# A decoder layer on one core: the weight preparation moves from the first stage to the third, and two kinds of transposes move from TensorE to the DMA

## The chip, the core and the metric

The kernel runs on one core of a Trainium2 chip. A core has TensorE (PE, matrix products), VectorE (DVE), ScalarE (ACT), GpSimd (POOL) and SyncE (SP, which here only issues transfers), each with its own instruction stream that runs in order; they meet at semaphores. Sixteen DMA engines carry the transfers. The metric is the device time of one execution in microseconds, the median of three runs.

## The reference

Three sub-layers on x of shape 2 x 2048 x 512, each followed by a residual sum and a layer norm.

1. Tree attention, causal, 16 heads. Each token has five sigmoids per head, and the similarity of two tokens is a sum of products of agreements along the tree:

```python
paths = sigmoid(x @ Wp + bp)                      # 16 heads x 5
agree = pq * pk + (1 - pq) * (1 - pk)
sim = cumprod(agree, -1).sum(-1) / 5
attn = softmax(where(causal, -inf, sim))
x = layernorm(x + (attn @ (x @ Wv)) @ Wo)
```

2. Cross attention of x to 77 context rows, with a mask: `q, k, v` projections with biases, softmax over 77, output projection.

3. A gated feed-forward of inner width 2048 with ternary weights and rounded activations:

```python
wq = clip(round(w * scale), -1, 1) / scale        # scale = 1 / mean(|w|), of w_gate, w_up, w_down
y = bitlinear(silu(bitlinear(x, w_gate)) * bitlinear(x, w_up), w_down)
```

## The kernel before

It has four stages, each a block of code with a common start and end for all engines, ahead of them a small block that makes constants and one (`cross_keys_values`) that makes the keys and values of the 77 context rows.

**Features (`features_and_values`).** x is taken in 8 chunks of 512 tokens, that is 32 tiles of 128, batches in turn. Per tile PE transposes x (`turn`, L390) and multiplies it with `w_vz`, the values' and the paths' weights side by side (`project`, L400, in two halves of 296 columns). ACT and DVE copy the results out. Per chunk ACT takes a tanh, and DVE builds 32 products per head and token, which it splits in two float16 halves (`parts`, L619 and L620): the similarity is then one dot product of such features. PE transposes `parts` (`turn_features`, L444), ACT copies that to `featT` (L523), SP stores values and features to HBM (`v_d`, `feat_d`). Between the tiles the same stage prepares the three feed-forward weights: POOL loads a weight once, in four pieces of 128 x 2048 (`natural`), DVE sums magnitudes (L569), a product with ones totals them, ACT rounds (L490), DVE clips to -1, 0, 1 in bfloat16 (L587, L588), PE transposes (L414), ACT copies out (L497).

**Tree attention.** 8 items of four heads. SP loads keys, queries and values of an item from HBM in four chunks, after the block has begun for item 0, and in advance for the others.

**Cross attention.** 8 units of 512 tokens. Its order is one written list of jobs, the `course`: every engine walks the same list and does its own part of each job. `("load", u)` is SP's: four things of unit u, among them `tree_ctxT` (L960) and in four transfers `tree_inverse` (L964). `("scale", u)` is DVE's: it multiplies the two (L972), and PE's `out` of unit u reads the product. Of unit u the PE part runs out, turn, query 0 to 3, scores, softT, weigh, out2. In a steady phase the list has, at the place in question:

```python
jobs += [("exp", u, 2), ("invert", u, 2), ("scores", u, 3), ("query", u + 1, 0), ("query", u + 1, 1),
         ("load", u + 2), ("scale", u + 2), ("query", u + 1, 2), ("exp", u, 3), ("softT", u, 2),
         ("invert", u, 3), ("query", u + 1, 3), ("weigh", u, 2), ("cap", u + 2), ("bias", u + 1)]
```

SP's part of `("load", u)` waits for `("out", u - 1, 3)` and `("cap", u - 1)` on DVE, which free the buffers. SP has nothing else in a phase but the one `store`.

**Feed-forward.** 32 tiles of 128 tokens with the ternary weights held in SBUF; activations are transposed by the DMA (`xqT`, `hqT`).

## Time and profile before

| | us |
|---|---|
| median of 3 runs (1707.23 to 1712.35) | 1709.02 |
| profiled execution, its own time | 1709.75 |
| its span | 1707.9 |
| PE busy | 1575.5 (92%) |
| DVE busy | 1370.1 (80%) |
| ACT busy | 973.5 (57%) |
| POOL busy | 301.0 (18%) |

The span runs from the first to the last instruction; all windows below are counted from its start. Stages by the first product of each on PE: features from 26, tree attention from 248, cross attention from 842, feed-forward from 1358. A share of busy time says which engine may bound a stage, not which does: that is read from what each waits for.

### The profile page before, as it was taken

How to read it: one execution, taken by the hardware profiler on the slowest of the kernel's cores; microseconds unless marked ns; L12 is line 12 of the kernel's file. 1: busy time of each engine (PE TensorE's matmuls, PEld its weight loads, DVE VectorE, ACT ScalarE, POOL GpSimd, SP SyncE). 2: the span in 40 equal slices, each digit the busy share in tenths (PEclk: the TensorE clock that was granted, in tenths of full speed). 3: DMA queues.
4: the chain of work that ended last, by engine and by line, in shares of the span. 5: the costliest groups of instructions: out<-in, count | busy, mean ns of one | idle time of the engine just before them, and what ended most of it. 6: DMA issues, size and time to landing. Idle time of an engine off the chain costs nothing. (4 is left out here: it accounts for less than half of the span.)

```text
span 1707.9 us, 39315 instructions
## 1 busy us (share of the span) xinstructions
PE 1575.5 (92%) x16254; PEld 845.5 (50%) x16254; DVE 1370.1 (80%) x1556; ACT 973.5 (57%) x1166; POOL 301.0 (18%) x324
## 2 busy tenths in 40 slices
PE   7988849999999999999879999999999699999997
PEld 5766624444444444444335555555555344444443
DVE  2876538999999999999747778778777499999995
ACT  1555538999999999999413333323323345555442
POOL 3113000000000000000012132133222123344444
PEclk9999969999999999999889999999998899999999
DMA  7466465516334254442122302321300255444443
GB/s 244 151 182 204 123 154 144 110 46 138 77 85 107 54 133 109 109 96 65 37 79 79 103 26 78 103 65 49 93 26 1 81 96 118 111 111 116 113 111 81
DMA packets 213371, 171.00 MB, mean 100 GB/s; under 512 B 100043, under 2 KB 173771, under 8 KB 213221
## 3 DMA queue, kind: packets, MB, share of 16 engines
q1 hardware_dynamic: 209381, 156.23, 35.5%
q0 software_dynamic: 3840, 12.59, 2.5%
q8 instruction: 117, 1.92, 0.5%
q14 instruction: 33, 0.27, 0.1%
HBM read 105.33 MB, written 42.47 MB: 87 GB/s over the span
## 5 line engine op out<-in xcount | busy, mean ns | idle before, releaser
L871 ACT ACTIVATE probs<-psum 128x1024 f32<-128x1024 f32 (+3 forms) x640 | 532.3, 914 | 55.9 <-PE psum L809 31.5
L914 DVE TENSOR_TENSOR sums<-sums,probs 128x2048 f32<-128x2048 f32 (+2 forms) x224 | 414.6, 1851 | 20.3 <-ACT probs L871 1.1
L805 PE MATMUL psum<-queryT,keyT 128*32 128x512 f16 (+3 forms) x5120 | 339.6, 349 | 24.9 <-DMA value<-v_d 15.1
L821 PE MATMUL psum<-probs,value 128*32 128x512 f32 (+3 forms) x2560 | 297.3, 529 | 17.4 <-ACT numer L877 15.2
L805 PEld LDWEIGHTS psum<-queryT,keyT 128*32 128x32 f16 x5120 | 151.3, 97 | 221.6 <-issue 103.8
L1508 PE MATMUL psum<-ternaryT,xqT 128*128 128x512 bf16 x1024 | 227.7, 381 | 15.2 <-DMA xqT<-xq 12.3
L1539 ACT ACTIVATE hid<-psum,undo 128x512 f32<-128x512 f32 x128 | 87.4, 684 | 156.6 <-PE psum L1508 156.6
L1508 PEld LDWEIGHTS psum<-ternaryT,xqT 128*128 128x128 bf16 x1024 | 100.3, 98 | 138.2 <-DMA xqT<-xq 13.2
L1266 POOL TENSOR_TENSOR rstd<-moments,eps 128x4 f32<-128x4 f32 x16 | 3.2, 198 | 822.7 <-DVE moments L1324 822.7
L400 PE MATMUL psum<-w_vz,xT 128*128 128x296 f32 x512 | 134.0, 415 | 6.0 <-ACT xT L478 6.0
L914 DVE TENSOR_TENSOR sums<-probs 128x2048 f32<-128x2048 f32 (+1 forms) x48 | 105.7, 2202 | 24.2 <-ACT probs L871 24.1
L1168 PE MATMUL psum<-xw_o,cT 128*128 128x512 f32 x256 | 121.8, 620 | 0.7 <-ACT cT L1248 0.7
L1516 PE MATMUL psum<-ternaryT,hqT 128*128 128x512 bf16 x512 | 117.4, 383 | 4.3 <-DMA hqT<-hq 4.3
L1168 PE MATMUL psum<-xw_o,tree_ctxT 128*128 128x512 f32 x256 | 117.5, 610 | 2.3 <-PEq L660 2.3
L1202 PE MATMUL psum<-resT,xw_q 128*128 128x512 f32 x256 | 115.6, 606 | 0.7 <-ACT resT L1241 0.7
L1280 POOL TENSOR_TENSOR soft<-soft,inv 128x1232 f32<-128x1232 f32 x32 | 72.7, 2273 | 244.8 <-DVE inv L1359 244.8
L400 PEld LDWEIGHTS psum<-w_vz,xT 128*128 128x128 f32 x512 | 94.9, 190 | 34.5 <-ACT xT L478 7.9
L809 PE MATMUL psum<-identity,causal 128*32 128x128 f16 x2048 | 110.1, 220 | 0.8 <-issue 0.8
L821 PEld LDWEIGHTS psum<-probs,value 128*32 128x32 f32 x2560 | 78.4, 110 | 62.3 <-ACT probs L871 21.9
L1633 DVE SCALAR_TENSOR_TENSOR hid<-psum,undo,hid 128x512 f32<-128x512 f32 x128 | 95.5, 746 | 15.3 <-PE psum L1508 11.9
L1246 ACT ACTIVATE softT<-psum 77x2048 f32<-77x2048 f32 x32 | 59.8, 1868 | 82.9 <-PE psum L1212 82.8
L1234 ACT ACTIVATE soft<-soft 128x1232 f32<-128x1232 f32 x32 | 39.3, 1228 | 98.4 <-DVE soft L1352 98.4
(117 smaller groups left out, 2030.6 us busy)
## 6 DMA issues: line engine op xcount, KB each, us to landing
keyT<-feat_d SPq DMA_DIRECT2D x128, 128.0 KB, 3.0
queryT<-feat_d SPq DMA_DIRECT2D x64, 256.0 KB, 4.7
xs<-in_x SPq DMA_DIRECT2D x8, 1024.0 KB, 6.2
v_d<-vs SPq DMA_DIRECT2D x32, 256.0 KB, 6.2
feat_d<-featT SPq DMA_DIRECT2D x8, 1024.0 KB, 4.4
value<-v_d SPq DMA_DIRECT2D x32, 256.0 KB, 5.9
ctxT_d<-numer SPq DMA_DIRECT2D x32, 256.0 KB
tree_ctxT<-ctxT_d SPq DMA_DIRECT2D x8, 1024.0 KB, 5.7
```

The lines of the kernel that those rows point to most:

```text
L400: last = nc.tensor.matmul(bank[VZ[t % 2][half]][:, 0:HALF], xT[b][:, t, d, :], w_vz[:, d, half * HALF:(half + 1) * HALF], start=(d == 0), ...
L805: last = nc.tensor.matmul(to[k:k + 32, e, q0:CH], keyT[:, kt // NT, h, keys:keys + 32], queryT[:, qc, h, q0:CH], start=True, stop=not diag ...
L809: last = nc.tensor.matmul(to[k:k + 32, e, q0:q0 + P], core.causal[:, k:k + 32], core.identity16[:], start=False, stop=True)
L821: last = nc.tensor.matmul(psum[32 * h:32 * h + 32, NUM, q0:CH], value[:, kt // NT, kt % NT, 32 * h:32 * h + 32], probs[n % RING][:, h, q0:CH],
L871: nc.scalar.activation(probs[n % RING][:, 2 * u:2 * u + 2, q0:CH], places(n, u)[:, :, q0:CH], ACT.Exp, scale=1.0 / DEPTH).then_inc(exped.s ...
L914: nc.vector.tensor_tensor(into[:, :, q0:CH], other[:, :, q0:CH], tile[:, :, q0:CH], ALU.add)\
L1168: last = nc.tensor.matmul(out, of[:, d, t * P:(t + 1) * P], w[:, d, :], start=(d == 0), stop=(d == ND - 1))
L1202: last = nc.tensor.matmul(bank(k), wq[:, d, t * P:(t + 1) * P], xT[:, d, :], start=(d == 0), stop=(d == ND - 1))
L1508: last = nc.tensor.matmul(psum[:, banks[c % len(banks)], :], xqT[n % 2][:, d, :], w[:, d, c * CH:(c + 1) * CH], start=(d == 0), stop=(d == ...
L1516: last = nc.tensor.matmul(psum[:, DOWN[n % 2], :], hqT[n % 2][:, c, :], downT[:, c, :], start=(c == 0), stop=(c == NI - 1))
L1539: nc.scalar.activation(hid[n % 2][:, c * CH:(c + 1) * CH], psum[:, GATE[c % 2], :], ACT.Silu, scale=undo[n % U][:, 0:1]).then_inc(silu_don ...
L1633: nc.vector.scalar_tensor_tensor(out=part, in0=psum[:, UP[c], :], scalar=undo[n % U][:, 1:2], in1=part, op0=ALU.mult, op1=ALU.mult).then_i ...
```

## The change

- Features: the 8 chunks go straight, batch 0 first, with no loop. PE's part is only turn and project. The features are transposed by the DMA (four transfers of 128 x 1024 float16 a chunk, issued by SP). The context keys and values come after the last tile instead of before the first. The first loads are issued in the constants' block. From chunk 4 on SP also loads a chunk of item 0 of the tree attention, into buffers that now live through both stages.
- The weights' preparation is in the cross attention. Each weight is fetched twice (once to sum, once to round) in 8 pieces of 128 x 1024 with two buffers, by SP. In all 49 short lists of jobs (`weight_jobs`) are put behind the jobs `query`, `bias` and `norm1` of the course. A ternary piece is transposed by the DMA.
- The feed-forward keeps two of its x2 tiles more in the buffer of `tree_inverse`; the rest of it and the tree attention's steps are as they were.

```diff
-            def turn_features(k, b, i, tiles):
-                for t in tiles:
-                    pe.wait_ge(f_kept.sem, f_kept.part(k, t - 1))
-                    for g in range(H // 2):
-                        r = t * H + 2 * g
-                        last = nc.tensor.transpose(bank[FT[t % 2]].bitcast(F16)[:, g * P:(g + 1) * P],
...
+            def store_features(k):
+                b, i = divmod(k, PER_BATCH)
+                sp.wait_ge(split, k + 1)
+                sp.sem_inc(turning, 1)
+                after(sp, core.f_stored[k % 2], FS * (k // 2))
+                for t in range(NT):
+                    sp.dma_start_transpose(featT[k % 2][:, :, t * P:(t + 1) * P],
+                                           parts[k % 2][:, t * H:(t + 1) * H].rearrange("p h s f -> p (h s f)"))\
+                      .then_inc(f_turned[k % 2], 16)
+                sp.wait_ge(f_turned[k % 2], 16 * NT * (k // 2 + 1))
...
+            load_x(1)
+            load_kv()
+            for k in range(CHUNKS):
+                if k + 2 < CHUNKS:
+                    sp.wait_ge(x_turned, NT * (k + 1))
+                    load_x(k + 2)
+                if k:
+                    store_features(k - 1)
+                store_v(k)
+                if k >= PER_BATCH:
+                    c = k - PER_BATCH
+                    stored_chunks(core, sp, c)
+                    load_item(core, sp, 0, c)
+            store_features(CHUNKS - 1)
...
+            pe.wait_ge(tile_loaded[0], 16)
+            turn(0)
+            pe.wait_ge(w_loaded, 48)
+            for g in range(TILES):
+                k, t = divmod(g, NT)
+                if g + 1 < TILES:
+                    turn(g + 1)
+                project(g)
+            context_keys()
+            context_values()
...
+            fetches = [("fetch", n, s, again) for n in range(len(weights)) for again in range(2) for s in range(PARTS)]
+            yield fetches[:2]
+            for r, (_, n, s, again) in enumerate(fetches):
+                jobs = [("ternary" if again else "sum", n, s)] + fetches[r + 2:r + 3]
+                if (s, again) == (PARTS - 1, 0):
+                    jobs.append(("total", n))
+                if r + 1 < len(fetches) and fetches[r + 1][3]:
+                    jobs.append(("round",) + fetches[r + 1][1:3])
+                yield jobs
...
+        SPOTS = ("query", "bias", "norm1")
+        course = with_weights(start() + [job for u in range(UNITS - 2) for job in phase(u)] + close(UNITS - 1))
...
+                elif kind == "fetch":
+                    n, s, again = job[1:]
+                    if again:
+                        if s >= 2:
+                            ternary_made.wait(sp, k, ("ternary", n, s - 2))
+                        else:
+                            summed.wait(sp, k, ("sum", n, PARTS - 2 + s))
+                    elif s >= 2:
+                        summed.wait(sp, k, ("sum", n, s - 2))
...
+                elif kind == "ternary":
+                    n, s = job[1:]
+                    ternary_made.wait(sp, k, job)
...
+                    rounded.wait(dve, k, ("round", n, s))
+                    if (n, s) != (0, 0):
+                        ternary_turned.wait(dve, k - 1, ("ternary",))
```

Where the instructions stand. First SP's queue in a steady phase of the cross attention, before: the loads of one unit and the store that follows them (`x_d` is the stored result, `x2_d` in the code).

```order
L960 DMA tree_ctxT<-ctxT_d 128x4x512 [waits inverse_stored,cap_made,x_kept_by_dve]
L964 DMA tree_inverse<-inverse_d 32x4x512 x4
L1143 DMA mask_in<-in_mask_BxSxS_ik 128x4x77
L1145 DMA x_in<-in_x 128x4x512
L1155 DMA x_d<-res 128x4x512 [waits ln_normed]
```

The same place of SP's queue after the change, from the store of the phase to the loads:

```order
L1079 DMA x_d<-res 128x4x512 [waits ln_normed]
L1068 DMA_TRANSPOSE ternaryT<-ternary 128x8x128 [waits ternary_made]
L1061 DMA natural<-in_L_ffn_w_gate 128x8x128 [waits ternary_made]
L1068 DMA_TRANSPOSE ternaryT<-ternary 128x8x128 [waits ternary_made]
L1061 DMA natural<-in_L_ffn_w_gate 128x8x128 [waits ternary_made]
L1068 DMA_TRANSPOSE ternaryT<-ternary 128x8x128 [waits ternary_made]
L1061 DMA natural<-in_L_ffn_w_gate 128x8x128 [waits ternary_made]
L812 DMA tree_ctxT<-ctxT_d 128x4x512 [waits inverse_stored,cap_made,x_kept_by_dve]
L816 DMA tree_inverse<-inverse_d 32x4x512 x4
L1042 DMA mask_in<-in_mask_BxSxS_ik 128x4x77
L1044 DMA x_in<-in_x 128x4x512
```

Ahead of the loads there now stand transfers that wait for DVE's ternary pieces.

DVE at the same place before: the last scores of unit u (three rows), then the scale of unit u + 2, then the sums and inverse of unit u, and the mask's cap.

```order
L1347 TENSOR_TENSOR soft<-psum,cap 128x1232 [waits x_made,sums_inverted]
L1351 TENSOR_REDUCE top<-soft 128x16 [waits x_kept_by_dve]
L1352 TENSOR_TENSOR soft<-soft,top 128x1232 [waits x_dve_chain]
L972 TENSOR_TENSOR tree_ctxT<-tree_ctxT,tree_inverse 128x2048 [waits tree_inverse_loaded,tree_ctxT_loaded,scores_shifted]
L1358 TENSOR_REDUCE total<-soft 128x16 [waits x_exped]
L1359 RECIPROCAL inv<-total 128x16 [waits x_dve_chain]
L1365 TENSOR_SCALAR cap<-mask_in 128x308 [waits x_chunk_loaded,sums_inverted]
```

DVE there after the change:

```order
L1316 TENSOR_TENSOR soft<-soft,top 128x1232 [waits x_dve_chain]
L1267 TENSOR_SCALAR ternary<-natural 128x1024 [waits ternary_turned,natural_rounded,scores_shifted]
L1268 TENSOR_SCALAR ternary<-ternary 128x1024 [waits x_dve_chain]
L1267 TENSOR_SCALAR ternary<-natural 128x1024 [waits ternary_turned,natural_rounded]
L1268 TENSOR_SCALAR ternary<-ternary 128x1024 [waits x_dve_chain]
L824 TENSOR_TENSOR tree_ctxT<-tree_ctxT,tree_inverse 128x2048 [waits tree_inverse_loaded,tree_ctxT_loaded]
L1267 TENSOR_SCALAR ternary<-natural 128x1024 [waits ternary_turned,natural_rounded]
L1268 TENSOR_SCALAR ternary<-ternary 128x1024 [waits x_dve_chain]
L1267 TENSOR_SCALAR ternary<-natural 128x1024 [waits ternary_turned,natural_rounded]
L1268 TENSOR_SCALAR ternary<-ternary 128x1024 [waits x_dve_chain]
L1322 TENSOR_REDUCE total<-soft 128x16 [waits x_exped]
```

The weight lists came in on both sides of the scale; the second ternary piece stands directly ahead of it, in other phases a sum does.

Last, SP's queue in the second half of the features after the change (there is no such piece before, where the item loads stood behind the stage's end):

```order
L286 DMA_TRANSPOSE featT<-parts 128x8x128 [waits features_split,features_stored0]
L286 DMA_TRANSPOSE featT<-parts 128x8x128 x3
L291 DMA feat_d<-featT 128x8x512 [waits features_turned0]
L277 DMA v_d<-vs 128x4x128 [waits z_kept,v_kept]
L277 DMA v_d<-vs 128x4x128 x3
L487 DMA keyT<-feat_d 32x4x512 [waits features_stored1,v_stored1]
L487 DMA keyT<-feat_d 32x4x512 x3
L490 DMA queryT<-feat_d 64x4x512 x2
L491 DMA value<-v_d 128x4x128
```

The loads of item 0 now follow the stores of each later chunk in one queue.

## Rows read from the trace of the kernel before

**Rows 1.** Three stretches: busy time per engine, granted clock, DMA share, GB/s.

```profile
0.00:26.00 26.00, 15.17 (x56) 10.16 (x56) 10.70 (x38) 0.09 (x1) 1.40 (x13) 1.00 0.68 232
26.00:248.00 222.00, 176.38 (x1094) 136.87 (x1094) 135.44 (x182) 110.04 (x141) 38.69 (x48) 0.95 0.56 168
842.00:1351.00 509.00, 489.02 (x3456) 275.97 (x3456) 367.83 (x504) 154.26 (x160) 128.45 (x72) 0.97 0.22 64
```

**Rows 2.** Timeline of PE: start, length, instruction, idle before and its end.

```profile
26.35 1.07 PE L390 MATMUL psum<-identity,xs 128*128 128x128 f32 x8 [1.95 <-ACTq L42]
...
204.73 0.60 PE L390 MATMUL psum<-identity,xs 128*128 128x128 f32 x4
...
209.16 0.60 PE L390 MATMUL psum<-identity,xs 128*128 128x128 f32 x4
...
214.48 4.21 PE L400 MATMUL psum<-w_vz,xT 128*128 128x296 f32 x16
...
248.01 0.62 PE L805 MATMUL psum<-queryT,keyT 128*32 128x512 f16 x4 [15.10 <-DMA value<-v_d]
```

**Rows 3.** Timeline of DVE, last piece of the last chunk's features.

```profile
226.40 2.29 DVE L620 TENSOR_TENSOR parts<-feat,parts 128x2048 f16<-128x2048 f32 x1
```

**Rows 4.** Transfers: queue, count, KB each, median us from issue to landing.

```profile
tree_ctxT<-ctxT_d SPq DMA_DIRECT2D x8, 1024.0 KB, 5.7
tree_inverse<-inverse_d SPq DMA_DIRECT2D x32, 256.0 KB, 7.6
natural<-in_L_ffn_w_gate POOLq DMA_DIRECT2D x16, 256.0 KB, 5.4
w_vz<-in_L_attn_Wv SPq DMA_DIRECT2D x1, 1024.0 KB, 10.1
xqT<-xq SPq DMA_TRANSPOSE x32, 2.6
hqT<-hq SPq DMA_TRANSPOSE x32, 4.3
```

**Rows 5.** One steady phase of the cross attention, columns as in rows 1.

```profile
1104.40:1163.66 59.26, 59.26 (x433) 33.65 (x432) 46.25 (x63) 19.29 (x20) 16.11 (x9) 1.00 0.26 74
```

**Rows 6.** What DVE waited for in that phase: total, times, longest.

```profile
DVE total L1358 <- ACT soft L1234: 2.6, 2, 1.4
DVE res L1318 <- PE psum L1168: 1.6, 2, 0.9
DVE soft L1347 <- PE psum L1208: 1.5, 2, 1.2
```

**Rows 7.** Timelines of SP and DVE: loads and scale of units 1 and 6.

```profile
864.20 0.37 SPq L960 DMA_DIRECT2D tree_ctxT<-ctxT_d  x1
...
875.26 2.29 DVE L972 TENSOR_TENSOR tree_ctxT<-tree_ctxT,tree_inverse 128x2048 f32<-128x2048 f32 x1 [11.53 <-DMA tree_inverse<-inverse_d]
...
1145.35 0.37 SPq L960 DMA_DIRECT2D tree_ctxT<-ctxT_d  x1
...
1163.66 2.29 DVE L972 TENSOR_TENSOR tree_ctxT<-tree_ctxT,tree_inverse 128x2048 f32<-128x2048 f32 x1
```

**Rows 8.** DVE's groups of the weights: count, total busy, mean ns.

```profile
L569 DVE TENSOR_REDUCE row_sums<-natural 128x1 f32<-128x2048 f32 x12 | 27.1, 2277 | 0.0
L587 DVE TENSOR_SCALAR ternary<-natural 128x2048 bf16<-128x2048 f32 x12 | 14.9, 1245 | 0.0
L588 DVE TENSOR_SCALAR ternary<-ternary 128x2048 bf16<-128x2048 bf16 x12 | 8.6, 716 | 0.4
```

**Rows 9.** DVE reads the scores, PE starts the next softT.

```profile
1113.43 1.44 DVE L1347 TENSOR_TENSOR soft<-psum,cap 128x1232 f32<-128x1232 f32 x1 [1.15 <-PE psum L1208]
...
1116.76 1.91 PE L1212 MATMUL psum<-identity,soft 128*77 128x128 f32 x16
```

**Rows 10.** Item 0's loads, and one tile of the feed-forward; columns as in rows 1.

```profile
239.00:248.00 9.00, 0.00 (x0) 0.00 (x0) 0.00 (x0) 0.00 (x0) 0.00 (x0) 0.50 0.76 177
1500.50:1510.90 10.40, 10.40 (x49) 4.67 (x48) 9.84 (x17) 5.14 (x6) 4.22 (x6) 1.00 0.50 114
```

More of the change, by code:

```diff
@@ L326, in features_and_values @@
[L326 to L347 removed]
+        TURN, VZ = (0, 1), ((2, 3), (4, 5))
@@ L449, in tail @@
-            def tail(k, b, i, sums, ternaries, tiles):
-                if tiles[0] == 0:
-                    pe.wait_ge(split.sem, split.done(k))
-                    pe.wait_ge(t_kept.sem, t_kept.part(STEPS - 1, 0) if ternaries is None
-                               else t_kept.part(ternaries, 2 * (NT - 2)))
-                turn_features(k, b, i, tiles)
-                if ternaries is not None:
-                    turn_ternary(ternaries, NT - 2)
-                    turn_ternary(ternaries, NT - 1)
@@ L527, in tail, with keep_xT @@
-            def tail(k, b, i, sums, ternaries, tiles):
-                keep_features(k, b, i, tiles)
-                if ternaries is not None:
-                    keep_ternary(ternaries, NT - 2)
-                    keep_ternary(ternaries, NT - 1)
-            steady = schedule(main, tail)
-            with act.Fori(0, STEPS - 1) as i:
-                steady(i)
-            steady(STEPS - 1, last=True)
-        @block.gpsimd
-        def _(pool):
-            for n, w in enumerate(weights):
-                for q in range(NT):
-                    if n:
-                        pool.wait_ge(ternary_made.sem, ternary_made.part(n - 1, q + 1))
-                    for first in range(0, QB, 4):
-                        c, r = divmod(q * QB + first, w.shape[0] // P)
-                        pool.dma_start(natural[q][:, first * P:(first + 4) * P].rearrange("p (r e) -> p r e", e=P),
-                                       w.rearrange("(r p) (c e) -> c p r e", p=P, e=P)[c][:, r:r + 4])\
-                            .then_inc(nat_loaded[q], 16)
+            def keep_xT(g):
+                k, t = divmod(g, NT)
+                act.wait_ge(x_turned, g + 1)
+                nc.scalar.activation(xT[k % 2][:, t].rearrange("p d q -> p (d q)"), bank[TURN[g % 2]],
+                                     ACT.Copy).then_inc(xT_kept, 1)
@@ L610, in main, with products @@
+            def products(k, own):
+                dve.wait_ge(tanh_done, k + 1)
+                after(dve, split, k)
+                s = zs[k % 2][:].rearrange("p t (h m) -> p (t h) m", m=DEPTH)
                 own.link(nc.vector.tensor_copy(prods[:, :, 1:2], s[:, :, 0:1]))
@@ L1036, in cross_attention, with weight_jobs, with_weights @@
         rstd = [sb(f"rstd{n}", [P, NT]) for n in range(2)]
+        natural = [sb(f"natural{n}", [P, BLOCKS * P]) for n in range(2)]
+        ternary = sb("ternary", [P, BLOCKS * P], BF16)
+        row_sums = sb("row_sums", [P, PARTS])
+        mean, scale = sb("mean", [P, 1]), sb("scale", [P, 1])
         psum = core.psum
-        WIDE, ROUND_ROBIN = ("scores", "softT"), ("out", "out2", "turn", "query")
-        BY_DVE, BY_ACT = ("out", "out2", "scores"), ("turn", "query", "softT", "weigh")
+        WIDE, ROUND_ROBIN = ("scores", "softT"), ("out", "out2", "turn", "query", "total")
+        BY_DVE, BY_ACT = ("out", "out2", "scores", "total"), ("turn", "query", "softT", "weigh")
+        def weight_jobs():
+            fetches = [("fetch", n, s, again) for n in range(len(weights)) for again in range(2) for s in range(PARTS)]
[7 more added lines that the diff above has]
+                yield jobs
+        def with_weights(course):
+            spots = [k for k, job in enumerate(course) if job[0] in SPOTS]
+            todo, done, out = list(weight_jobs()), 0, []
+            for k, job in enumerate(course):
+                out.append(job)
+                if job[0] in SPOTS:
+                    upto = len(todo) * (spots.index(k) + 1) // (len(spots) - 2)
+                    for jobs in todo[done:upto]:
+                        out += jobs
+                    done = max(done, upto)
+            return out
         def start():
@@ L1106, in cross_attention @@
         scaled = Signal(sem("probs_scaled"), kinds("invert"), course)
+        natural_loaded = [Signal(sem(f"natural_loaded{n}"), lambda job, n=n: 16 * fetch_loads(job)
+                                 if job[0] == "fetch" and job[2] % 2 == n else 0, course) for n in range(2)]
+        summed = Signal(sem("natural_summed"), kinds("sum"), course)
+        weight_scaled = Signal(sem("weight_scale_ready"), kinds("total"), course)
+        rounded = Signal(sem("natural_rounded"), kinds("round"), course)
+        ternary_made = Signal(sem("ternary_made"), kinds("ternary"), course)
+        ternary_turned = Signal(sem("ternary_turned"), kinds("ternary", by=16), course)
         dve_chain, pool_chain = sem("x_dve_chain"), sem("x_pool_chain")
@@ L1284, in _ @@
                 take(k, job)
-        LINKS = {"out": 3, "out2": 3, "norm1": NT - 1, "norm2": NT - 1, "scores": 1, "invert": 1, "cap": 1, "scale": 0, "unpack": 0}
+        LINKS = {"out": 3, "out2": 3, "norm1": NT - 1, "norm2": NT - 1, "scores": 1, "invert": 1, "cap": 1, "scale": 0, "unpack": 0, "sum": 0,
+                 "total": 2, "ternary": 1}
         def links(job):
```

594 lines of the change are left out of this document (255 added, 339 removed).

## The prediction

> **What bounds the kernel now.** I read the stages first, then what PE waited for in each, then the places where the change puts something.
>
> The features' stage runs from 26 to 248, and PE is busy in 176 us of these 222 [rows 1]. About 142 of it is turn and project. The period of a tile is the distance of two turns, 209.16 - 204.73 = 4.43 us [rows 2]; 32 tiles make 141.8. The rest is the transposes of features and weights, their waits on ACT's copies, and a tail: PE's last project ends at 214.48 + 4.21 = 218.69 and the first product of the tree attention comes at 248.01, having waited 15.1 us for the item's loads [rows 2]. So this stage and what stands before it take 248 us around 142 us of work that must be done.
>
> The cross attention is the opposite. PE is busy 489 us of 509 [rows 1], and in a steady phase 59.26 of 59.26 [rows 5]. DVE is second: 46.25 us busy, 13.0 idle. But of the idle time only 1.6 + 1.5 = 3.1 us are waits for PE [rows 6]; the others are waits inside its own chain (ACT's exponentials, POOL's roots, the stored unit). If PE were infinitely fast, DVE's walk through a phase would still take 59.26 - 3.1 = 56.2 us. PE thus leads by 3 us, no more. The slack at one place is as small: DVE frees the scores' banks at 1113.43 + 1.44 = 1114.87, and PE needs them for softT at 1116.76 [rows 9], 1.9 us later.
>
> The tree attention (594 us) and the feed-forward are not touched where they are bound, and I cost them at nothing.
>
> **The features' stage, step by step.** It no longer has features' and weights' transposes on PE.
> - Start. The constants' block issues the first loads. `w_vz` landed 10.1 us after its issue with much ahead of it in the queue [rows 4]; now 0.25 MB is ahead. At the 232 GB/s of the first window [rows 1] 1.5 MB take 6.5 us. I take the first project at 11.5 (8 to 14), where it was 27 to 28 before, since the context's products (PE busy 15.2 us there, [rows 1]) go to the end.
> - 32 tiles at 4.43: 141.8, so the last project ends at 153.3. DVE follows: its work per chunk is what it had without the weights, and PE now waits for no transposed feature.
> - Tail. From last project to last split was 226.40 + 2.29 - 218.69 = 10.0 us [rows 2, 3]; it stays. Then SP issues four transposes of 1024 columns. One of 512 columns landed after 2.6, one of 2048 after 4.3 [rows 4]; I take 3.2, and 1.55 us of SP for each issue (estimated between them), so the last lands 4.65 + 3.2 = 7.9 us after the split. One store's issue (0.4), one change of blocks (PE sat 1.95 at one, [rows 2]), and 1 us for loads still in flight: 153.3 + 10.0 + 7.9 + 0.4 + 2 + 1 = 174.6. The context's 15.2 us of PE with its copies end some us earlier and are covered.
> - The tree attention starts at 174.6 instead of 248.0, with item 0 loaded: **-73** (bounds -60 and -80).
>
> **The cross attention.** Work added: 24 sums and 24 ternary pieces of 1024 columns, half of the rows' 2048. A sum is 2.28 / 2 = 1.15 us, a piece (1.25 + 0.72) / 2 + 0.05 = 1.05 [rows 8]. With the 6 to 7 lists that a phase has, DVE gets 6.7 us more. Work alone would nearly fit: 46.3 + 6.7 = 53 of 59.3.
>
> What does not fit is the order. SP walks the same course as DVE. Before, SP issued unit 6's loads at 1145.35, as soon as DVE had left `out`, and DVE came to the scale at 1163.66: 18.3 us for loads to land [rows 7]. Now three lists (behind norm1, query 0 and query 1) stand in SP's queue before the loads, and each has a transfer that waits for DVE's piece or sum of that list. The last of these is DVE's last instruction ahead of the scale. So SP cannot issue the loads before DVE stands at the scale, and DVE waits there for the whole landing. How long that takes is seen once in the trace, where load 1 stands behind the unpacking: issue 864.20, scale 875.26, 11.06 us, of which DVE was idle [rows 7]. (By the medians: the last of four `tree_inverse` is issued some 2 us in and lands 7.6 later [rows 4], 10 us.) Ahead of the loads SP now issues a fetch (0.5) or a transpose and a fetch (2.0), and their 0.5 MB are in flight (0.5): 12.1 us after a sum, 13.6 after a ternary piece.
>
> It happens at the scales of units 2 to 7, that is in six phases. Behind DVE's wait stand invert, cap and the scores of the next unit; behind these PE's softT, with 1.9 us slack [rows 9]. From there on PE waits, and DVE's chain is the period:
> - 56.2 less 1.2 (one wait for an exponential, half of 2.6 in two, falls inside the new wait, [rows 6]) = 55.0
> - lists 6.7; landing, mean of T, S, T, S, S before scales 3 to 7, 12.7
> - a ternary piece waits until the one before has been transposed: where two follow each other, 3.2 + 0.2 = 3.4; where a list follows another closely its tile was fetched one list ago (5.4 us to land, [rows 4]) and costs 1 to 3. Together I take 5.3 a phase (2.7 for the four adjacent pairs alone, 8 at most)
> - 79.7, which is 20.4 more than 59.3. Five phases from scale 2 to scale 7: 102.
>
> The phase up to scale 2 begins slowly, as PE is ahead: scale 1 later by 3.5 (1 MB of fetches before it), its second half 3.5 of lists, 12.1 landing, less 1.3: +17.8. After scale 7 there is no load any more; two chains of ternary pieces remain, one of four pieces in a row (3 x 3.4 and the work), of which PE's own work covers half: +8.
>
> Cross attention: 102 + 17.8 + 8 = **+128** (bounds +88, where nothing but issue, 10 us of landing and the lists' work counts, and +155).
>
> The sum: 1709.75 - 73 + 128 = 1764.75, and as this execution is 0.7 above the median, **1764**.
>
> **A page against it.** The rows have the DMA transposing 16 blocks of 128 x 128 in 4.3 us [rows 4], so a chunk's 32 blocks in about 9 with the issues. The Trainium skill (VectorE: DVE Perf Modes, The three transpose paths) has 390 ns for a block on TensorE and 1309 ns on the DMA, and its rules prefer TensorE where PSUM will do. By it 32 blocks take 41.9 us, 8 chunks 335, the tree attention would begin near 365, and the time would be about 1955. The trace speaks against it by a factor of nearly 5, if its figure is read as a rate rather than as the latency of a single block; I leave it 0.01.
>
> **The rivals.**
> - *The loads are not late enough to matter; faster.* The mechanism: the wait at the scale is taken up by DVE's and PE's lead. Then the lists' work fits in the 13.0 us of idle [rows 5], cross attention costs 8 to 12, and the time is 1709 - 73 + 10 = 1646. For it: DVE's busy share. Against: rows 6 and 9. It decides below 12 us per phase in six phases (73 / 6): if a phase costs less than that, the kernel is faster, and I have 17.8 to 20.4. 0.13 for all that end faster.
> - *The features' stage becomes bound by the transfers.* A chunk moves x, values and features, 3.1 MB; at full share the stage's 168 GB/s at 0.56 are 300 GB/s [rows 1], 10.5 us. Transposes: the feed-forward's tile has 5.2 us of share [rows 10], less 1.7 for 0.5 MB, for 2560 columns; 4096 make 5.6. Sum 16.1 of 17.7 us. With item 0's 1.3 MB at 177 GB/s and 0.76 [rows 10], 5.6 more, 21.7 us in chunks 4 and 5, 18.2 in 6 and 7 (no x). I expect slips of SP, covered by the double buffers; if transfers hold PE in every chunk at 22 us, it costs 35 and the time is 1799. 0.10.
> - *The waits add up more mildly* (PE recovers part of each phase): cross +88, time 1724; it is inside the range.
> - The two halves cancel within 0.3%: 0.03.
>
> **How the numbers follow.** The forecast, slower by the late loads, holds 0.73 with a range of its own of 1724 to 1795 (-60 with +150; -80 with +95). The next rival upwards adds to it; I set the range at 1722 to 1805. It leaves out the faster case (0.13), the cancelling (0.03) and some above. A measurement of this kernel tells 0.3% (5 us) from no change. Faster 0.13, same 0.03, slower 0.84.
>
> **What the profile after would show.** The first product of the tree attention near 175 and its period unchanged. In the cross attention six waits of DVE at the scale (L824) for `tree_inverse`, 12 to 14 us each, some 75 in all; SP's issue of `tree_ctxT` less than 3 us after the last sum or ternary piece; PE no longer at 100% in a phase but near 75%, idle before softT; phases of 75 to 83 us, those with ternary pieces longer. The forecast is wrong if DVE's waits there are below 6 us, if DVE reaches the scale and finds the loads there, or if the features' tiles have a period clearly over 4.43.

## The result and the profile after

The changed kernel takes 1829.94 us (median of 4 runs, 1825.88 to 1831.87) against 1708.12 before: a ratio of 1.0705, interval 1.0683 to 1.0727. It is slower, as forecast, but by 122 us where 55 were forecast, and outside the range of 1722 to 1805.

The stages of the profiled execution (span 1830.1). One stretch a row, the columns as in [rows 1], engines in the order PE, PEld, DVE, ACT, POOL; the last row is five whole phases of the cross attention, from one store to the fifth after it:

```profile
0.00:186.45 186.45, 156.35 (x697) 118.69 (x698) 86.80 (x137) 39.28 (x83) 1.33 (x12) 0.96 0.87 225
186.45:778.00 591.55, 558.40 (x10113) 271.20 (x10113) 543.12 (x320) 542.84 (x672) 0.00 (x0) 0.99 0.36 91
778.00:1479.60 701.60, 517.95 (x3462) 295.31 (x3462) 441.81 (x596) 181.55 (x186) 128.92 (x74) 0.86 0.35 93
1479.60:1830.10 350.50, 333.89 (x1507) 150.80 (x1536) 310.12 (x504) 164.62 (x191) 132.09 (x190) 0.99 0.47 106
...
921.93:1364.56 442.63, 322.26 (x2178) 185.49 (x2176) 281.91 (x372) 115.38 (x117) 80.43 (x45) 0.86 0.37 97
```

| stage | before | after | difference | forecast |
|---|---|---|---|---|
| up to the tree attention | 248.0 | 186.45 | -61.6 | -73 |
| tree attention | 594.0 | 591.55 | -2.4 | 0 |
| cross attention | 516.0 | 701.6 | +185.6 | +128 |
| feed-forward | 349.9 | 350.5 | +0.6 | 0 |

So 58 of the 67 us that the forecast lacks lie in the cross attention, 11 in the features' stage, and the tree attention gives 2.4 back. A phase takes 442.63 / 5 = 88.5 us, where it took 59.3 [rows 5] and 79.7 were forecast. What DVE waited for in these five phases (total, times, longest):

```profile
DVE tree_ctxT L824 <- DMA tree_inverse<-inverse_d: 76.5, 5, 17.3
DVE ternary L1267 <- DMA ternaryT<-ternary: 22.1, 8, 3.4
...
DVE res L1282 <- PE psum L1093: 13.9, 11, 2.2
DVE total L1322 <- ACT soft L1165: 6.8, 5, 1.4
DVE soft L1311 <- PE psum L1139: 3.2, 6, 1.4
```

The first row is the wait that was forecast, at the place that was forecast. SP's timeline shows where it comes from: the last of three transposes, its fetch, and only then the loads of unit 5.

```profile
1135.70 1.24 SPq L1068 DMA_TRANSPOSE ternaryT<-ternary  x1
1136.99 0.57 SPq L1061 DMA_DIRECT2D natural<-in_L_ffn_w_up  x1
1137.67 0.57 SPq L812 DMA_DIRECT2D tree_ctxT<-ctxT_d  x1
1138.28 2.01 SPq L816 DMA_DIRECT2D tree_inverse<-inverse_d  x4
```

DVE's timeline around it; in brackets the idle time before an instruction and what ended it:

```profile
1134.52 0.69 DVE L1267 TENSOR_SCALAR ternary<-natural 128x1024 bf16<-128x1024 f32 x1 [3.30 <-DMA ternaryT<-ternary]
1135.25 0.43 DVE L1268 TENSOR_SCALAR ternary<-ternary 128x1024 bf16<-128x1024 bf16 x1
1150.04 2.29 DVE L824 TENSOR_TENSOR tree_ctxT<-tree_ctxT,tree_inverse 128x2048 f32<-128x2048 f32 x1 [14.36 <-DMA tree_inverse<-inverse_d]
...
1157.93 4.61 DVE L1268 TENSOR_SCALAR ternary<-ternary 128x1024 bf16<-128x1024 bf16 x1
```

DVE is done at 1135.7, SP issues 2 us later, the loads land 12.4 us after that. The last row is one that was not forecast: the same second pass that takes 0.43 us above takes 4.61. POOL's timeline beside it has the addition of the bias:

```profile
1157.31 4.94 POOL L1211 TENSOR_TENSOR res<-res,bo_all 128x2048 f32<-128x2048 f32 x1
```

It ends at 1162.25 and DVE's pass at 1162.54. This happens in two of the five phases; in the other three the second instruction of cap (L1330) meets the addition and takes 4.49 us instead of 0.32. The groups of DVE in the five phases show how much of that there is (count, total, mean ns):

```profile
L1249 DVE TENSOR_REDUCE row_sums<-natural 128x1 f32<-128x1024 f32 x16 | 19.2, 1216 | 0.3
L1268 DVE TENSOR_SCALAR ternary<-ternary 128x1024 bf16<-128x1024 bf16 x16 | 15.2, 949 | 0.6
L1330 DVE TENSOR_SCALAR cap<-cap 128x308 f32<-128x308 f32 x5 | 14.1, 2824 | 0.2
...
L1267 DVE TENSOR_SCALAR ternary<-natural 128x1024 bf16<-128x1024 f32 x16 | 12.1, 754 | 22.1 <-DMA ternaryT<-ternary 22.1
```

The end of the features' stage, first SP's queue, from the last store of chunk 6's features to that of chunk 7's:

```profile
166.50 0.40 SPq L291 DMA_DIRECT2D feat_d<-featT  x1
167.00 4.62 SPq L277 DMA_DIRECT2D v_d<-vs  x4
171.72 2.84 SPq L487 DMA_DIRECT2D keyT<-feat_d  x4
174.60 1.25 SPq L490 DMA_DIRECT2D queryT<-feat_d  x2
175.90 0.60 SPq L491 DMA_DIRECT2D value<-v_d  x1
176.64 6.52 SPq L286 DMA_TRANSPOSE featT<-parts  x4
185.01 0.40 SPq L291 DMA_DIRECT2D feat_d<-featT  x1
```

And DVE's split of chunk 7, which these transposes wait for:

```profile
162.44 2.29 DVE L454 TENSOR_TENSOR parts<-feat,parts 128x2048 f16<-128x2048 f32 x1
```

The split ends at 164.7 and the transposes begin at 176.6: SP is 11.9 us behind.

### The profile page after: what moved, and what is told of

Read it like the earlier page. It is cut to its first block and busy times, and to the rows that moved or that the text cites. A ratio compares the mean times of both kernels' runs of the same rounds, so it can differ in the third digit from the quotient of the medians.

```text
span 1830.1 us, 38029 instructions
## 1 busy us (share of the span) xinstructions
PE 1566.6 (86%) x15777; PEld 836.0 (46%) x15806; DVE 1381.8 (76%) x1557; ACT 928.3 (51%) x1132; POOL 262.3 (14%) x276
## 5 line engine op out<-in xcount | busy, mean ns | idle before, releaser
L1472 PE MATMUL psum<-ternaryT,xqT 128*128 128x512 bf16 x1011 | 226.3, 381 | 16.2 <-DMA xqT<-xq 12.7
L1143 PE MATMUL psum<-identity,soft 128*77 128x128 f32 x512 | 70.0, 296 | 81.5 <-DVE soft L1311 81.5
L1217 POOL TENSOR_TENSOR soft<-soft,inv 128x1232 f32<-128x1232 f32 x32 | 71.9, 2248 | 424.0 <-DVE inv L1323 424.0
L1093 PE MATMUL psum<-xw_o,cT 128*128 128x512 f32 x256 | 127.6, 644 | 0.7 <-ACT cT L1185 0.7
L1133 PE MATMUL psum<-resT,xw_q 128*128 128x512 f32 x256 | 119.3, 620 | 0.7 <-ACT resT L1178 0.7
L1143 PEld LDWEIGHTS psum<-identity,soft 128*77 128x77 f32 x512 | 65.7, 163 | 98.9 <-issue 98.9
```

The source lines that it names most:

```text
L1093: last = nc.tensor.matmul(out, of[:, d, t * P:(t + 1) * P], w[:, d, :], start=(d == 0), stop=(d == ND - 1))
L1133: last = nc.tensor.matmul(bank(k), wq[:, d, t * P:(t + 1) * P], xT[:, d, :], start=(d == 0), stop=(d == ND - 1))
L1143: last = nc.tensor.transpose(psum[0:S2, h // 4, (h % 4) * P:(h % 4 + 1) * P], soft[t][:, h, :], core.identity[:])
L1472: last = nc.tensor.matmul(psum[:, banks[c % len(banks)], :], xqT[n % 2][:, d, :], w[:, d, c * CH:(c + 1) * CH], start=(d == 0), stop=(d == ...
```

## The experiments

All times are medians; a ratio is to the kernel before, run beside it on the same chip. "Phase" is the mean of the same five phases, between the stores of units 0 and 5.

### Loads first, two ternary buffers, and both

Loads first (in `start`, `("load", 1)` goes behind `("unpack",)` in the same way):

```diff
-                    ... ("out", u + 1, 3), ("norm1", u + 1),
+                    ... ("out", u + 1, 3), ("load", u + 2), ("norm1", u + 1),
...
-                     ("load", u + 2), ("scale", u + 2), ("query", u + 1, 2),
+                     ("scale", u + 2), ("query", u + 1, 2),
```

> The changed kernel with one thing moved: in the course the job load of unit u + 2 stands right behind the fourth out of unit u + 1, ahead of norm1 and its weight list (load 1 right behind unpack). Theory (SP's in-order queue holds the loads back until DVE stands at the scale): DVE's seven waits at the scale, 103.6 us in all, shrink to the one of unit 1 (some 10); the six others (89.8 us) go, less about 1.2 us a phase that come back as a wait for an exponential: 1830 - 83 = 1747 us (1735 to 1762), phases near 75 us instead of 88.5. Rival (the transfers are slow because the fetches and transposes fill the DMA, wherever the loads stand): the waits at the scale stay above 5 us each, or return at natural and ternary, and the time stays above 1790.

1749.2 us, ratio 1.024 (1.0223 to 1.0257), phase 74.4: the theory held. DVE's waits at the scale in the whole stage, 103.6 us in seven places before the edit:

```profile
DVE tree_ctxT L824 <- DMA tree_inverse<-inverse_d: 9.3, 1, 9.3
```

Only unit 1's is left. One place in a list of jobs is worth 81 us.

Two buffers:

```diff
-        ternary = sb("ternary", [P, BLOCKS * P], BF16)
+        ternary = [sb(f"ternary{n}", [P, BLOCKS * P], BF16) for n in range(2)]
...
-                        ternary_turned.wait(dve, k - 1, ("ternary",))
+                        ternary_turned[s % 2].wait(dve, k, ...)   # the piece two before
```

> The changed kernel with two buffers for the ternary piece instead of one, the order as it was. Theory (DVE waits 36.5 us in all for the transposes of its pieces, all of it on the path that sets the end): these waits go and the scale's stay near 104: 1830 - 33 = 1797 us (1790 to 1806). Rival (the wait only moves to the scale, since the landing is counted from the transposes): the waits at the scale grow by what is saved, and the time stays within 5 us of 1830.

1815.1 us, ratio 1.0628 (1.0611 to 1.0646), phase 85.5. The waits of the five phases for the transposes (22.1 us) are gone, and those at the scale have grown a little:

```profile
DVE tree_ctxT L824 <- DMA tree_inverse<-inverse_d: 80.6, 5, 17.4
```

They were 76.5. Of 36.5 us of waits 15 came back, neither the 33 of the theory nor nothing. The rest turned into other waits of DVE: in the whole stage 7.8 us for ACT's rounding (none before), 5.3 more at the scale, 2.8 more for a fetched piece and 2.3 more for PE. A wait that shows in the trace is not yet worth its length.

> Both edits of the two runs before: loads first and two ternary buffers. Theory: the two terms add, 1830 - 83 - 33 = 1714 us (1700 to 1730); DVE's work and its own chain are the period, near 68 us a phase (55 to 57 busy, some 9 of waits inside the chain), PE's granted clock back above 0.95. Rival (another wait takes their place, as DVE's for natural): above 1740.

1736.1 us, ratio 1.0166 (1.0149 to 1.0183), phase 71.9. That is 22 us above the expectation and outside its range, though not as high as the rival had it. The two edits add up (81 + 15 against 94 together), but 71.9 is not 59.3. In a phase DVE is busy 56.8 us and PE 63.2 at a granted clock of 0.93; neither is full. PE's in-order queue has the product that totals the sums (L1106 here). In one of the five phases shown here it waits for DVE's last sum before it can go on to the scores:

```profile
1019.75 1.08 PE L1150 MATMUL psum<-softT,xvalue 77*32 77x128 f32 x32
1029.57 0.60 PE L1106 MATMUL psum<-row_sums,ones 128*128 128x8 f32 x2 [8.74 <-DVE row_sums L1251]
1030.10 2.01 PE L1141 MATMUL psum<-xkeyT,qT 32*128 32x77 f32 x32
```

After the 8.7 us the scores take 2.01 us instead of 1.13: the granted clock is 0.50 there, its lower level. How the rest of the 12.6 us a phase divides was not tested.

### Without the weights

```diff
-        course = with_weights(start() + ...)
+        course = (start() + ...)
...
+            pool.memset(core.ternaryT[:], 0.0)
+            pool.memset(core.dequant[:], 1.0)
```

> The changed kernel without the weights' preparation: no fetch, sum, total, round or ternary job, the ternary weights are filled with zeros and the factors with ones by POOL, so the feed-forward multiplies zeros. It measures the features' part alone. Theory (all of the cross attention's extra 186 us comes from the weight jobs): cross attention back at 516 us, 1830 - 186 = 1644 us (1638 to 1652), tree attention still starting at 186.5. Rival (part of the loss is the place in memory or the buffers shared with the feed-forward): above 1660.

1656.2 us, ratio 0.9698 (0.9681 to 0.9714). The five phases take 296.33 us, to 0.01 what they took before the change. Of the 12 us over the expectation 9.3 I put down to this experiment's own work: the fill with zeros keeps POOL busy for 20.6 us at the start of the stage, and the part of it up to unit 0's store takes 123.7 us instead of 114.4, with DVE busy 84.1 us there instead of 69.4. So the features' part alone gives 52 us as measured and some 61 without the fill, and the weights' jobs cost all the rest: the rival, the place in memory or the shared buffers, has nothing left to explain.

### Fetches from POOL

The whole branch `kind == "fetch"` moves from SP's `take` to POOL's, with the same waits.

> The changed kernel with the weights' fetches issued by POOL instead of SP, at the same places of the course and with the same waits. Ahead of the loads of units 2, 4, 6 and 7 only sums stand, whose lists leave SP nothing now; ahead of those of 3 and 5 ternary pieces, whose transposes stay on SP. Theory (a wait for DVE in front of the loads is what makes them late, not their bytes): DVE's waits at the scales of units 2, 4, 6 and 7 (13.3, 17.3, 15.2, 15.9 us) fall under 3 us, those at 3 and 5 (13.7, 14.4) stay above 10, and the time is 1830 - 55 = 1775 us. Rival (the bytes of fetch and load together, DMA share above 1 while they land): all six stay above 8 us, time above 1805.

1794.0 us, ratio 1.0496 (1.0479 to 1.0514). DVE at the scales of units 2, 3 and 4:

```profile
873.52 2.27 DVE L824 TENSOR_TENSOR tree_ctxT<-tree_ctxT,tree_inverse 128x2048 f32<-128x2048 f32 x1
...
967.02 2.29 DVE L824 TENSOR_TENSOR tree_ctxT<-tree_ctxT,tree_inverse 128x2048 f32<-128x2048 f32 x1 [14.21 <-DMA tree_inverse<-inverse_d]
...
1042.46 2.28 DVE L824 TENSOR_TENSOR tree_ctxT<-tree_ctxT,tree_inverse 128x2048 f32<-128x2048 f32 x1
```

At units 2, 4, 6 and 7, where nothing stands on SP ahead of the loads, the wait is zero; at 3 and 5, where the transposes do, it is 14.2 and 14.7. That is the mechanism, place by place. The time falls by 36 and not by 55 us: the waits for transposes grow from 36.5 to 51.1, those for an exponential from 12.3 to 19.1.

### How long the landing is

What the forecast had too small: 15.3 us a wait in the mean of the five phases instead of 12.7. Over all six waits the excess lies where sums stand ahead of the loads (13.3, 17.3, 15.2 and 15.9; the two with ternary pieces, 13.7 and 14.4, are near the 13.6 that were forecast).

```diff
+        for k in reversed([k for k, job in enumerate(course) if job[0] == "load" and job[1] >= 2]):
+            first = max(n for n in range(k) if course[n][0] == "scores")
+            early = course[first:k]
+            if any(job[0] == "ternary" for job in early):
+                continue
+            course[first:k + 1] = [job for job in early if job[0] not in ("fetch", "round")] + \
+                [("hold",) + max(job[1:] for job in early if job[0] == "sum"), course[k]] + \
+                [job for job in early if job[0] in ("fetch", "round")]
...
+                elif kind == "hold":
+                    summed.wait(sp, k, ("sum",) + job[1:])
```

The edit puts the two fetches behind the loads. A first version ran without `reversed`, so that only unit 2 was changed:

> The changed kernel with the two fetches (512 KB each) that SP issues ahead of the loads of units 2, 4, 6 and 7 issued right behind those loads; SP still waits for the last of the two sums before it issues the loads, so their order against DVE stays. Theory (the landing is longer than the prediction's 12.1 us there because 1 MB is in flight ahead of it, some 4 us at the 240 GB/s of that stretch): DVE's waits at these four scales (13.3, 17.3, 15.2 and 15.9 us) fall to 11 to 12.5, those at 3 and 5 stay at 14, and the time falls by 5 to 14 us, to 1816 to 1825, less where a sum now waits for its late piece. Rival (the landing is that long by itself, since x and the mask follow in the same queue): the four waits stay above 14 us, time within 4 us of 1830.

1831.3 us, ratio 1.0702 (1.0684 to 1.072): the time did not move, as the rival said, and three of the four places were as before; at unit 2 the wait fell from 13.3 to 10.4 us, against the rival. With all four:

> The same edit as in the run before, which by an index that slipped had moved the fetches only ahead of unit 2's loads (there the wait went from 13.3 to 10.4 us; at units 4, 6 and 7, left as they were, it stayed at 15.1, 14.6 and 17.6). Now the two fetches stand behind the loads of all of units 2, 4, 6 and 7. Theory (bytes in flight ahead): the four waits come to 10 to 12.5 us, 61.7 together before and 42 to 48 now; the pieces then land later, so that sums and ternary pieces wait for some of it, and the time is 1816 to 1828. Rival: those of 4, 6 and 7 stay above 14 us.

1826.3 us, ratio 1.0676 (1.0658 to 1.0694). The four waits:

```profile
883.80 2.29 DVE L824 TENSOR_TENSOR tree_ctxT<-tree_ctxT,tree_inverse 128x2048 f32<-128x2048 f32 x1 [10.04 <-DMA tree_inverse<-inverse_d]
...
1057.90 2.29 DVE L824 TENSOR_TENSOR tree_ctxT<-tree_ctxT,tree_inverse 128x2048 f32<-128x2048 f32 x1 [11.09 <-DMA tree_inverse<-inverse_d]
...
1236.16 2.29 DVE L824 TENSOR_TENSOR tree_ctxT<-tree_ctxT,tree_inverse 128x2048 f32<-128x2048 f32 x1 [10.62 <-DMA tree_inverse<-inverse_d]
...
1320.02 2.29 DVE L824 TENSOR_TENSOR tree_ctxT<-tree_ctxT,tree_inverse 128x2048 f32<-128x2048 f32 x1 [11.42 <-DMA tree_inverse<-inverse_d]
```

43.2 us together instead of 61.7: the two fetches ahead cost 4.6 us a wait. Of this 3.9 lie between the issue of the first load and the scale (15.2 and 11.4 us in the mean of the four), near the 4.4 that 1 MB takes at the 239 GB/s of the stretch before scale 4; the rest is that SP, without a fetch to issue, comes to the first load earlier. The forecast had one fetch there, 0.5 us for its issue and 0.5 for its bytes. The time fell by 4 us only, which the two intervals do not tell from nothing: in the whole stage DVE now waits 7.7 us for ACT's rounding (none before) and 8.9 for late pieces of the sums (2.0 before). So the run shows what makes the landing long, not what it is worth.

### The end of the features' stage

The values' stores from POOL (`for k in range(CHUNKS): store_v(pool, k)` in a block of POOL, the line `store_v(k)` taken out of SP's loop):

> The changed kernel with the stores of the values (four a chunk, 4.6 us of SP's time) issued by POOL instead of SP in the features' stage; nothing else. Theory (from chunk 4 on SP's own queue is the bound of the stage: its issues and waits take 19.6 us a chunk against 17.7 of PE, so the last chunk's transposes start 11.9 us after its features are split): SP's chunk falls to 15 us, the last transposes start within 1 us of the split, the tree attention begins near 175.5 instead of 186.5: 1830 - 11 = 1819 us. Rival (the transfers themselves bound the stage, DMA share 0.87 there): the tree attention still begins after 184, time within 3 us of 1830.

1830.8 us, ratio 1.0704 (1.0686 to 1.0722): nothing, the rival was right. SP's queue at the same place, without the 4.6 us of stores:

```profile
149.50 0.39 SPq L292 DMA_DIRECT2D feat_d<-featT  x1
...
155.59 11.01 SPq L287 DMA_TRANSPOSE featT<-parts  x4
...
174.63 7.24 SPq L287 DMA_TRANSPOSE featT<-parts  x4
```

Four transposes of chunk 6 take 11.0 us to issue, where they took 7.6, and the last ones start at 174.6. The mean DMA share from 100 to 150 us is 1.02 (0.95 with the stores on SP): the queue waits for the transfers, not the other way round. Item 0's loads at the head of the tree attention instead:

```diff
-                if k >= PER_BATCH:
-                    c = k - PER_BATCH
-                    stored_chunks(core, sp, c)
-                    load_item(core, sp, 0, c)
...
+            for c in range(QC):
+                stored_chunks(core, sp, c)
+                load_item(core, sp, 0, c)
```

> The changed kernel with the loads of item 0 taken out of the features' stage and put at the head of SP's part of the tree attention, chunk by chunk; nothing else. Theory (from chunk 4 on item 0's loads, small packets, fill the DMA beside the transposes, share 0.95 to 1.0, and SP's queue runs 12 us behind at the end): the last chunk's transposes start within 2 us of its features' split (164.7) and the last feature store is issued near 173. The loads then stand after it, so the tree attention begins about as late, 181 to 188 us, and the time is 1830, within 6. Rival (the transposes alone hold the queue back): they start after 170 and the tree attention begins after 190, time above 1836.

1829.3 us, ratio 1.0704 (1.0666 to 1.0742), and SP's queue again:

```profile
165.37 5.39 SPq L286 DMA_TRANSPOSE featT<-parts  x4
172.61 0.36 SPq L291 DMA_DIRECT2D feat_d<-featT  x1
173.57 3.01 SPq L483 DMA_DIRECT2D keyT<-feat_d  x4
```

Without the loads beside them the transposes start 0.1 us after the split and issue in 5.4 us; then the loads take the time that was saved, and the tree attention begins at 185.97. The 12 us are the price of item 0's loads, whether they are paid in the stage or behind it; that part of the change, loading item 0 early, gained nothing.

### Spread lists, and an instruction beside POOL

On top of loads first and two ternary buffers, the lists go to other places of the course, the job `total` in a list of its own:

```diff
-        SPOTS = ("query", "bias", "norm1")
+        SPOTS = (("out2", 3), ("invert", 1), ("load", 0), ("exp", 2), ("scale", 0), ("query", 3), ("invert", 0))
+        def is_spot(job):
+            if job[0] in ("load", "scale"):
+                return job[1] >= 1
+            return (job[0], job[-1]) in SPOTS
```

> Loads first and two ternary buffers as before, and the 49 lists (now 52, the total in one of its own) spread over seven places of a phase where DVE waits anyway (behind out2 3, invert 0 and 1, load, exp 2, scale, query 3) instead of six, of which five lie in its second half. Theory (DVE's work nearly fits, 57 us busy of a phase; what is lost in the run with both edits, 72 us a phase, is PE and DVE waiting for each other in turn where the lists crowd): phases of 62 to 65 us, 1736 - 6.5 x 8 = 1684 us (1668 to 1700). Rival (the work itself, 10 us more of DVE, is the loss wherever it stands): phases stay at 70 or more, time above 1720.

1680.5 us, ratio 0.9834 (0.9817 to 0.985), phase 65.2: faster than the kernel before, by 1.7%. DVE has no less to do, it is busy 59.2 us of a phase where it was busy 56.8; but it idles 6.0 us instead of 15.0, as the lists now fill waits that it had anyway, and the granted clock is 0.99 instead of 0.93. Then cap behind the scale, with the values' stores on POOL and without:

```diff
-                     ("scale", u + 2), ("query", u + 1, 2), ... ("weigh", u, 2), ("cap", u + 2), ("bias", u + 1)]
+                     ("scale", u + 2), ("cap", u + 2), ("query", u + 1, 2), ... ("weigh", u, 2), ("bias", u + 1)]
```

> The run before with the values' stores on POOL and the job cap moved from the end of the phase to right behind the scale. Theory: the stores give 11 us; cap, which takes 4.5 us instead of 0.3 where it runs beside POOL's bias addition, gives up to 2 us a phase: 1684 - 11 - 10 = 1663 us (1645 to 1685), faster than the kernel before by 2 to 3%. Rival (the lists take the blocked time in cap's place, and the features' tail is bound by transfers): the same time as the run before it.

> The spread version with the job cap alone moved behind the scale; the values' stores stay on SP. Theory (the stores' queue gives nothing, as its own run says; cap beside POOL's work takes 26.6 us in five phases and 3.2 beside none): 1663 us, as with both. Rival (the stores' queue gave part of the 18 us): 1670 or more.

1662.6 us, ratio 0.9722 (0.9705 to 0.9738), and 1663.8, ratio 0.9727 (0.9701 to 0.9753): the cap alone gives 17 us, and the values' stores give nothing that the intervals tell. Its two instructions in five phases of the spread version:

```profile
L1338 DVE TENSOR_SCALAR cap<-mask_in 128x308 f32<-128x308 int32 x5 | 16.6, 3313 | 0.0
...
L1339 DVE TENSOR_SCALAR cap<-cap 128x308 f32<-128x308 f32 x5 | 10.0, 1999 | 0.2
```

And with cap moved (values' stores on POOL):

```profile
L1344 DVE TENSOR_SCALAR cap<-cap 128x308 f32<-128x308 f32 x5 | 1.6, 321 | 0.2
L1343 DVE TENSOR_SCALAR cap<-mask_in 128x308 f32<-128x308 int32 x5 | 1.6, 313 | 0.0
```

Of these 23.4 us 4.1 come back: `soft - top` now stands beside POOL in places, 32.9 us instead of 28.8.

Is POOL's addition the cause? In the changed kernel it was moved ahead of the scale, `("bias", u + 1)` before `("load", u + 2)`, the list behind it left in place; in the fastest version too.

> The changed kernel with POOL's addition of the bias (4.6 us) moved ahead of the load and the scale, where DVE works on scores or waits; the weight list that stood behind it stays where it was. Theory (a DVE instruction of the kinds of cap and of the ternary's second pass does not end before the POOL instruction beside it): the stretched ones, three second passes of 4.6 us and five caps of 0.9 and 2.8 us in five phases, fall to 0.43 and 0.32 each, DVE's busy time there from 281.9 to about 255, and the time to 1830 - 30 = 1800 us (1795 to 1812). Rival (they are slow for another reason, as the transfers beside them): busy time as before, time within 5 us of 1830.

1828.9 us, ratio 1.0686 (1.0647 to 1.0724): nothing gained that the interval shows, but not for the rival's reason. Cap's second instruction falls from 14.1 to 1.6 us and the second pass from 15.2 to 6.8; but another instruction now stands beside the addition, and DVE's busy time in the five phases falls only from 281.9 to 279.4. Its group, and one of it:

```profile
L1318 DVE TENSOR_TENSOR soft<-soft,top 128x1232 f32<-128x1232 f32 x20 | 47.2, 2360 | 0.7
```

```profile
1124.69 1.44 DVE L1313 TENSOR_TENSOR soft<-psum,cap 128x1232 f32<-128x1232 f32 x1
1126.17 1.44 DVE L1317 TENSOR_REDUCE top<-soft 128x16 f32<-128x1232 f32 x1
1127.64 5.12 DVE L1318 TENSOR_TENSOR soft<-soft,top 128x1232 f32<-128x1232 f32 x1
```

POOL works from 1124.74 to 1131.45. DVE's first two instructions, one from PSUM and one a reduction, take their 1.44 us; the third, with two inputs in SBUF, ends 1.3 us after POOL is free. The group was 28.8 us in the changed kernel.

> The fastest version so far with POOL's bias addition moved ahead of the scale as well, so that POOL does it between two inverts. Theory: POOL is then busy while DVE does scores and less beside the ternary pieces; DVE's busy time falls by 1 to 2 us a phase: 1655 us (1648 to 1662). Rival (POOL's next invert comes 4.6 us later and PE waits for it at softT): 1668 or more.

1670.0 us, ratio 0.9773 (0.9749 to 0.9798), slower than the version it came from (the intervals do not overlap), as the rival had it, though not for its reason: the same group takes 47.2 us instead of 32.9, and none of PE's waits is put down to POOL.

## Why the prediction was wrong in size

The direction and its cause were forecast rightly, and the signs that were named came: six waits at L824 (13.3 to 17.3 us, 89.8 in all, where 12 to 14 and 75 were named), SP's issue 2 us after the last piece, PE busy 73% of a phase. The size failed in the cross attention, +185.6 us where even the upper bound was +155. Over the five phases three terms of the sum were too small: DVE's waits for PE, put at zero (17.9 us), DVE's work (17.3) and the landing (13.0). In the features' stage it was the last term of the tail (11).

**The features' stage (-61.6 for -73).** The start was right (first project at 12.2, forecast 11.5), so was the period (last project ends at 154.7, forecast 153.3; 4.45 us a tile) and the split (164.7, forecast 163.3). The step that failed is the last of the tail, "1 us for loads still in flight": it is 11.9, and item 0's loads in SP's queue and in the DMA are what fills it. The rival of a stage bound by transfers was half right: the DMA share is 0.95 from 100 to 150 and 1.00 from 150 on, but PE was never held; the backlog showed only at the end.

**The cross attention, mechanism.** Right in its place, in who waits and why: moving the loads takes all six waits away, moving the fetches takes away just those four that had nothing but fetches in front. The rival by which the lists' work fits into DVE's idle time was false in this order and nearly true in a better one: the spread version with cap moved has phases of 62.2 us.

**The cross attention, size.** Five phases, in us, by the terms of the sum (forecast per phase times 5):

| term | forecast | measured |
|---|---|---|
| landing at the scale | +63.5 | +76.5 |
| waits for the transposed piece | +26.5 | +22.1 |
| DVE's work | +33.5 | +50.8 |
| DVE's waits for PE [rows 6] | -15.5 | +2.4 |
| waits for an exponential | -6 | -6.1 |
| sum | +102 | +145.7 (146.3 between stores) |

- *Landing.* "Their 0.5 MB are in flight (0.5)" was the failing step: it is 1 MB where sums stand ahead, and fetches and their issue cost 4.6 us instead of 1.0. So the phases with ternary pieces are not the longer ones, as was forecast: all five take 87.8 to 88.9.
- *DVE's work.* The 32 pieces' own durations were right (a sum 1.21, forecast 1.15; passes 0.69 + 0.43). What was missing is the place: two second passes of 4.6 us instead of 0.43 (8.4 us), and cap, 5.9 us more than before in these phases, all beside instructions of POOL; two totals add 1. The forecast had no term for DVE beside POOL.
- *Waits for PE.* I let them go to zero, because PE led by 3 us. They came to 18.3 us, where they had been 15.9. Of these 4.6 stand in the first half of the phases, ahead of the stall, as before (4.2), with PE busy throughout at a granted clock of 1.00. 1.2 are for the product that totals the sums. The other 12.6, 11.7 before, stand behind the scale, and there each landing stops PE as well. First a row of PE's timeline, then the stretch around it, columns as in [rows 1]:

```profile
1168.51 3.67 PE L1143 MATMUL psum<-identity,soft 128*77 128x128 f32 x16 [14.36 <-DVE soft L1311]
...
1168.50:1172.10 3.60, 3.59 (x17) 3.60 (x18) 3.50 (x4) 1.06 (x2) 0.00 (x0) 0.50 0.82 204
```

PE comes back at the lower clock: a softT that took 1.91 us at 2.4 GHz [rows 9] takes 3.67 in four of the five phases, at 1.2 GHz, and DVE meets PE again behind it. The granted clock of the five phases is 0.86 where it was 1.00. That the lower clock is what brings these waits back is read from such rows; no run tested it by itself. I treated PE as infinitely fast, but two in-order queues that wait for each other in turn do not hide each other's waits.

The phase up to scale 2 came to +29.5 for +17.8, by the same terms: DVE's work +15.0 where 3.5 of lists stood, and two waits for a transposed piece (4.6) that were left out. The close came to +9.8 for +8.

## What to carry to other kernels

A load that is issued as soon as a buffer is free loses that when anything that waits for a later step is put ahead of it in its queue; the place in the order cost more here (81 us) than all the work that was added to DVE (71 us in the stage, stretched instructions included). Put background work where the engine waits anyway, count the bytes in flight ahead of a load at the measured rate, and look at what the other engines do at that moment. A forecast that turns an engine's waits into zero because another becomes slower should be asked whether the first one is stopped too.

## What the runs showed of the hardware

- **DVE beside POOL.** A DVE instruction that only touches SBUF (cap, the second ternary pass, `soft - top`) and meets POOL's addition of the bias is not just slower, it ends shortly after POOL does (0.3 and 1.3 us in the two cases above): 0.32 us of work becomes 4.5, 0.43 becomes 4.6, 1.44 becomes 5.12. One that reads PSUM and a reduction were not held. The Trainium skill (SBUF — State Buffer, SBUF: two separate sides) says that the two engines share a pair of ports under an exclusive lock, held for a whole instruction, for DVE's instructions in a two-port mode or with two SBUF inputs; the rows agree for both kinds, cap and the ternary pass with one input and `soft - top` with two; that the first two run in a two-port mode is not a thing that a row shows.
- **Transposes by the DMA.** A transfer of 128 x 1024 in float16 landed 3.1 us after its issue at best and 4.1 in the median (x32, up to 8.3), with 1.24 us of SP's time where the transfers keep up and up to 5.0 where they don't. That is 8 blocks of 128 x 128. By the Trainium skill's figure (VectorE: DVE Perf Modes, The three transpose paths), 1309 ns a block, it would be 10.5 by estimate; the trace speaks against it as a rate, and the forecast's 3.2 for the bare landing is what the ternary pieces' transposes took in the median (x24, 3.1 to 3.3).
- **A full DMA.** While the late loads land, the share is 1.03 to 1.06 at 239 to 265 GB/s.
